# Selective-scan layers: where the decays and the states of a quarter of the units are kept

### Which function is being tuned?

```python
def _selective_scan(u, delta, A, Bm, Cm, D):
    def step(h, inp):
        u_t, d_t, b_t, c_t = inp
        dA = jnp.exp(d_t[:, :, None] * A)                         # decay
        h = dA * h + (d_t * u_t)[:, :, None] * b_t[:, None, :]    # scan; the right term is the drive
        y = jnp.einsum('bds,bs->bd', h, c_t)                      # product with c, sum over states
        return (h, y)
    ...
    return ys.transpose(1, 0, 2) + u * D

for i in range(DEPTH):      # 4 layers
    x = _mamba_layer(x, in_proj_w[i], conv_w[i], conv_b[i], x_proj_w[i], dt_proj_w[i], dt_proj_b[i], A_log[i], D[i], out_proj_w[i])
```

### What does the change do?

The decays of a unit whose product is GpSimd's are written into `state_g` (SBUF) and scanned there in place. The two PSUM buffers of `decay` then alternate among VectorE's own units only. The wait for GpSimd's previous product moves from the scan to the write of the decays.

```diff
+        held_by = lambda U: state_g if on_pool(U) else decay[:, by_dve(U) % 2, :]
...
-                if U >= 2:
-                    if on_pool(U - 2):
-                        act.wait_ge(s["scan_done"], U - 1)
-                    else:
-                        act.wait_ge(s["prod_v"], by_dve(U - 1))
+                if on_pool(U):
+                    if by_pool(U):
+                        act.wait_ge(s["prod_g"], by_pool(U))
+                elif by_dve(U) >= 2:
+                    act.wait_ge(s["prod_v"], by_dve(U) - 1)
                 p = U % UNITS
-                act.activation(decay[:, U % 2, :], delta_rep[:, r, :], ACT.Exp,
+                act.activation(held_by(U), delta_rep[:, r, :], ACT.Exp,
                                scale=neg_a[:, K // BATCH % 2, p:p + 1]).then_inc(s["exp_done"], 1)
...
-                    if on_pool(U):
-                        if by_pool(U):
-                            dve.wait_ge(s["prod_g"], by_pool(U))
-                        held = state_g
-                    else:
-                        held = decay[:, U % 2, :]
-                    dve.tensor_tensor_scan(held, decay[:, U % 2, :], drive[U % 3], 0.0, ALU.mult, ALU.add).then_inc(s["scan_done"], 1)
+                    held = held_by(U)
+                    dve.tensor_tensor_scan(held, held, drive[U % 3], 0.0, ALU.mult, ALU.add).then_inc(s["scan_done"], 1)
...
-                        dve.tensor_tensor(prod[:, U % RING_P, :], decay[:, U % 2, :], c_rep[:, sg, :], ALU.mult).then_inc(s["prod_v"], 1)
+                        dve.tensor_tensor(prod[:, U % RING_P, :], held, c_rep[:, sg, :], ALU.mult).then_inc(s["prod_v"], 1)
```

### Where does the old version spend its time?

How to read it: one execution, slowest core, us unless ns; L and a number is a source line. 1 busy time by engine, 2 the same in 40 slices (tenths; PEclk the granted TensorE clock), 3 DMA queues, 4 the chain that set the end, 5 groups by cost and what they waited for, 6 DMA issues and landing times.

```text
span 1887.8 us, 22636 instructions
## 1 busy us (share of the span) xinstructions
PE 1309.7 (69%) x7296; PEld 573.0 (30%) x7296; DVE 1378.6 (73%) x1769; ACT 887.2 (47%) x909; POOL 890.2 (47%) x478
## 2 busy tenths in 40 slices
PE   5578999999998899999473562835628346283433
PEld 3243333333334577676120110201102012020101
DVE  6486777777743423333199989899898998989997
ACT  2205555665664332332465373653735537355342
POOL 5410000000001000000198879887898888988985
PEclk9878999999999799998775675866758567586766
DMA  5550211220000000000442425224252241522420
GB/s 169 129 90 19 35 17 17 33 32 1 1 2 1 30 17 17 22 17 3 148 175 98 162 70 212 106 95 168 70 201 103 97 180 70 188 93 94 185 78 12
DMA packets 56668, 153.62 MB, mean 81 GB/s; under 512 B 8902, under 2 KB 16631, under 8 KB 56295
## 3 DMA queue, kind: packets, MB, share of 16 engines
q1 hardware_dynamic: 56602, 152.80, 25.0%
HBM read 127.80 MB, written 24.77 MB: 81 GB/s over the span
## 4 chain that ended last, share of the span: by engine, by line
DVE 13%; PE 12%; ACT 10%; issue 9%; POOL 8%; DMA 1%; SPq 0%; DVEq 0%; ACTq 0%; POOLq 0%
DVE m_decay L1526 8%; PE m_aside L1189 6%; POOL xn L1439 4%; DVE early L1526 3%; ACT m_decay L1385 2%; POOL early L1439 2%; DVE m_prod L1546 2%; PE m_aside L1224 1%; ACT L1385 1%; POOL m_prod L1449 1%; PE m_y L1247 1%; PE m_aside L1216 1%; POOL m_soft L1455 1%; PE m_y L1257 1%; PE m_aside L1197 1%
## 5 line engine op out<-in xcount | busy, mean ns | idle before, releaser
L1439 POOL TENSOR_TENSOR xn<-m_du_rep,m_b_rep 128x1024 f32<-128x1024 f32 x171 | 415.0, 2439 | 366.7 <-DMA m_du_rep<-du_scr 319.1
L1257 PE MATMUL m_y<-m_prod,m_ysel 128*32 128x512 f32 x1024 | 205.0, 943 | 373.8 <-DVE m_prod L1546 373.8
L1385 ACT ACTIVATE m_decay<-m_delta_rep,m_neg_a 128x1024 f32<-128x1024 f32 x256 | 284.9, 1117 | 351.7 <-DVE m_prod L1546 312.1
L628 ACT ACTIVATE c_probs<-c_pst 128x1024 f32<-128x1024 f32 x256 | 261.9, 1023 | 167.5 <-PE c_pst L517 167.5
L1526 DVE TENSOR_TENSOR_SCAN m_decay<-m_decay,xn 128x1024 f32<-128x1024 f32 x128 | 292.8, 2288 | 23.7 <-ACT m_decay L1385 20.7
L1546 DVE TENSOR_TENSOR m_prod<-m_decay,m_c_rep 128x1024 f32<-128x1024 f32 x192 | 234.7, 1223 | 28.9 <-PE m_y L1257 9.3
L657 DVE CUSTOM_DVE_ANT_0 c_junk<-c_pmax,c_window 128x512 bf16<-128x512 f32 x256 | 177.0, 691 | 98.9 <-PE c_pmax L470 91.2
L1439 POOL TENSOR_TENSOR early<-m_du_rep,m_b_rep 128x1024 f32<-128x1024 f32 x85 | 206.8, 2433 | 26.8 <-DVE m_decay L1526 20.3
L470 PE MATMUL c_pmax<-c_kpack,c_qpack 114*128 (+1 forms) x512 | 201.0, 401 | 24.8 <-DVE c_mx L657 14.5
L1257 PEld LDWEIGHTS m_y<-m_prod,m_ysel 128*32 128x32 f32 x1024 | 35.7, 147 | 537.5 <-DVE m_prod L1546 413.2
L660 DVE TENSOR_REDUCE c_mx<-c_pmax 128x1 f32<-128x512 f32 x256 | 176.1, 690 | 11.4 <-PE c_pmax L470 10.4
(11 more groups left out here) (169 smaller groups left out, 1541.3 us busy)
## 6 DMA issues: line engine op xcount, KB each, us to landing
m_delta_rep<-delta_scr SPq DMA_DIRECT2D x64, 512.0 KB, 7.2
m_du_rep<-du_scr SPq DMA_DIRECT2D x64, 512.0 KB, 8.1
m_b_rep<-bc_scr SPq DMA_DIRECT2D x32, 512.0 KB, 5.8
m_c_rep<-bc_scr SPq DMA_DIRECT2D x32, 512.0 KB, 6.5
delta_scr<-m_delta SPq DMA_DIRECT2D x16, 512.0 KB, 2.6
du_scr<-m_soft SPq DMA_DIRECT2D x16, 512.0 KB, 3.0
c_qpack<-parts_scr SPq DMA_DIRECT2D x72, 64.0 KB
c_kpack<-parts_scr SPq DMA_DIRECT2D x72, 64.0 KB
```

The costliest lines, as they stand in the source:

```text
L628: act.activation(probs[:, j % 8, :], pst[:, j % 2, :], ACT.Exp).then_inc(s["exp_done"], 1)
L1257: mm = pe.matmul(y[D_PER * j:D_PER * (j + 1), cut(n)], ysel[:, :], prod[:, (QUADS * Q + j) % RING_P, cut(n)], start=False, stop=True, skip ...
L1385: act.activation(decay[:, U % 2, :], delta_rep[:, r, :], ACT.Exp, scale=neg_a[:, K // BATCH % 2, p:p + 1]).then_inc(s["exp_done"], 1)
L1439: pool.tensor_tensor(drive[U % 3], du_rep[:, r, :], b_rep[:, sg, :], ALU.mult).then_inc(s["drive_done"], 1)
```

### How long did it take before?

| what | value |
|---|---|
| timed, median of 3 | 1880.98 us |
| profiled execution | 1889.6 us, span 1887.8 us |
| state-space layers | the last half of the span or so; mean busy shares there are DVE 9, POOL 8 to 9 tenths |
| busy, whole span | DVE 1378.6 us, PE 1309.7, POOL 890.2, ACT 887.2 |
| busy from 940 to 1887 us | DVE 864.08 us, POOL 800.73, PE 481.02, ACT 474.52 |
| scans on VectorE (L1526) | 256, of which 64 for GpSimd's units |

### Did it help?

Run time went up by 3.2%.

The changed kernel takes 1940.97 us, the median of 4 runs (1936.11 to 1958.88), and the kernel before took 1879.01 us on the same chip. The ratio is 1.0316, with a 95% interval of 1.0281 to 1.0351. It is slower by 62 us.

What follows compares the result with a forecast made beforehand. VectorE's pace gives way to GpSimd's 12.2 us plus a 2.29 us scan: 14.5 us per four units, 928 us for 64 groups against 820. With other work partly hidden, the stage gains 79 us: 1960 us, range 1920 to 2000.

Steps and rivals of the forecast that it cites:

- The main cause: State-space stage: 64 VectorE scans reading both operands from SBUF and GpSimd's instructions exclude each other; 88% chance of slower.
- Seeing it in the profile before: Trace before: VectorE instructions on two SBUF tiles beside GpSimd; a drive took 3.31 us for 2.44, another SBUF pair 7.77.
- The price of a group: Four units in the state-space stage: GpSimd's 12.2 us, then the scan keeping it out 2.29 us, 14.5 us in all.
- the block: GpSimd's one product and four drives per four units, 12.2 us; the scan wants to start after 10.5 us, waits for its end.
- Where the cost lands: State-space stage: each of 64 groups of four units takes 14.5 us, 928 us against 820 us.
- The freer ScalarE: ScalarE runs further ahead, removing VectorE's waits for decays, 20.7 us in one group of rows, off the new path.
- The sum: State-space stage: 928 us for 64 groups against 820, other work partly hidden; stage about 985 us, 79 us more.
- VectorE's new slack: VectorE's spare time in the state-space stage, into which additions, gates and weight work between units partly fit.
- the 907 us: State-space stage before the change: 820 us of groups, brought to about 907 us by additions, gates and weight work.
- GpSimd runs dry: State-space stage: a VectorE instruction on two SBUF tiles gets in only then, once in four units, after GpSimd's 12.2 us.

### Why was the prediction right, and which of its steps missed?

**The main cause.** The change makes 64 scans of VectorE read both operands from SBUF, and such a scan and GpSimd's multiplications exclude each other. The 64 scans cost 246.5 us in place of 146.0, and the kernel went from 1879.01 to 1940.97 us, a ratio of 1.0316 (1.0281 to 1.0351). Two experiments show it. With only the factor of these scans moved to SBUF, and the buffers and waits of before, the kernel took 1920.46 us where the kernel before took 1869.70. With GpSimd's drives cut to 16 of 1024 columns the changed kernel took 1853.01 us and the kernel before 1856.14; every one of these scans in the changed kernel then took 2.28 to 2.29 us.

**Seeing it in the profile before.** This step held. Other VectorE instructions with two SBUF inputs already stood between the scans: an addition that pushed a GpSimd drive from 2.4 to 3.31 us, and a multiplication of weights that took 7.77 us beside a busy GpSimd. The cut of the drives confirms the second: such multiplications took 7.92 us on the mean before and 1.21 us with it. So the exclusion already stretched these three instructions of the kernel before by 20 us. The Trainium skill, "SBUF — State Buffer", section "Who interferes with whom", says that a DVE instruction with two SBUF inputs contends with a GpSimd instruction that reads SBUF, and that issue order decides who blocks. By that rule, the traces agree in both directions: a GpSimd drive that came second took 3.31 us, and a scan that came second took 3.38 us.

**The price of a group.** The prediction took each group of four units to cost GpSimd's block of one product and four drives, 12.2 us, and then the scan, 14.5 us in all. The size of the block was a little off. In an undisturbed stretch GpSimd's instructions start 2.3 to 2.4 us apart though each is shown as up to 2.46 us long. In one group of the changed kernel the block lasted 11.8 us, and the next block began 14.1 us after the first had begun. The Trainium skill, "Perfetto Trace Analysis", section "GPSIMD Engine Instruction", advises to time these instructions by the start-to-start spacing and not by the reported duration. This case agrees: adding mean durations gave 12.2 us for a block that lasts 11.8, though a few of the drives behind that mean were stretched, as the one of 3.31 us.

The mechanism was at best half of it. In the changed kernel 60 of the 64 scans started while a GpSimd instruction ran, and in 36 of the 60 GpSimd had not paused before that instruction, as the prediction has it. But with 2.2 us of GpSimd's work taken out of each group, by cutting the drive of the second unit to 16 of 1024 columns, these scans kept a median of 3.37 us, and the kernel took 1909.09 us where the kernel before took 1882.73; the block would have left no wait and some 1860. In 48 of the 55 scans that met a GpSimd instruction there, GpSimd had paused before it. With the third unit's drive cut the median was 2.28 us. That drive waits for a buffer until the scan just ahead is done. VectorE then does one product, 1.2 us, before it wants to start the scan with two SBUF operands, and finds the drive under way. As an estimate from rows, this gives 12.8 us of VectorE's own work in a group plus 1.2 us, 14.0 in all, and the block gives 11.8 plus 2.3, 14.1. The last group of a pass took 13.99 us. The two limits lie so close together that a price reckoned from the block alone came near the measured one, which is luck.

**Where the cost lands.** The prediction charged every group alike. A pass is 8 groups, and by the distances between the starts of their scans, over the second to the seventh pass, it grew by 6.1 us. Of these, 3.8 are in the one group with GpSimd's extra products (`du_of`), where the scan takes 7.5 to 7.9 us in these six passes. Groups 3, 4 and 5 of the pass grew by 0.1 us at most or shrank, although their scans are 1.1 to 1.3 us longer. In groups 3 and 5 VectorE waited for decays before the change, and in group 4 for a buffer of its products, and the longer scan takes the place of that wait. Cutting the third unit's drive took 39.1 us off the scans as against cutting the second's, and waits for decays took back 21.1 us of it: 35.9 us, against 14.8. The times of the two (1901.80 and 1909.09 us, ratios 1.0122 and 1.013) can't be told apart.

**The freer ScalarE.** The prediction said that the change lets ScalarE run further ahead and so removes VectorE's waits for decays. That is wrong as a mechanism. The waits fell from 38.5 to 13.6 us in the changed kernel, but with GpSimd's drives cut they were 37.2 us with the new buffers and 33.3 us with the old. With the old buffers and only the factor moved they fell to 16.7 us. They fall because VectorE is late, and the buffers give nothing that can be measured. The wait for GpSimd's product that moved from VectorE to ScalarE is free too: added alone it gave 1873.38 us beside 1869.70.

**The sum.** The prediction added 79 us and it is 62, or 53.8 by the profiled spans. Its terms were 108 us for the 64 groups (928 less 820), less some 29 us of other work that was to fit into VectorE's new slack. No row gives the 29, nor the 907 us from which the sum started: the stage of the state-space layers runs from 941 us to the end at 1888, 947 us. That the time fell well inside the range is thus partly luck. By VectorE's account of the profile it is 100.5 us of longer scans, less 8.9 us on the three multiplications of weights, which meet GpSimd at a better moment (4.97 us each in place of 7.92), less 24.9 us of waits for decays, less 9.3 us of waits for the products' buffers, less 3.6 us of smaller terms: 53.8 us of span. The step that was mis-sized is the slack: what the waits and the other instructions gave back is 47 us and not 29.

### What carries over to other kernels?

Before an operand of a VectorE instruction moves from PSUM to SBUF, look in the trace for a VectorE instruction that already reads two SBUF tiles beside a busy GpSimd, and read how long it and its neighbour took. Then ask which VectorE instruction frees the buffer that GpSimd waits for: if the buffer comes free a microsecond before the instruction with two SBUF inputs is due, that instruction has to sit out the rest of what GpSimd then starts, however idle GpSimd was before. Price the stretch group by group, since where VectorE already waits for something else the longer instruction costs nothing, and where GpSimd has extra work it costs several times the mean.

### What did the runs show of the hardware that was not expected?

A blocked VectorE scan is not always let in between two GpSimd instructions, nor always kept out. In the changed kernel the scan at 1280.63 was passed over at the boundaries of 1281.59 and 1283.90. With the factor alone moved to SBUF, the scan in the same place of the pass got in at the first boundary. This is the timeline of that run:

```profile
1268.47 2.36 POOL L1441 TENSOR_TENSOR early<-m_du_rep,m_b_rep 128x1024 f32<-128x1024 f32 x1
...
1269.91 3.07 DVE L1533 TENSOR_TENSOR_SCAN early<-m_fixed,xn 128x1024 f32<-128x1024 f32 x1
...
1270.80 4.33 POOL L1457 TENSOR_TENSOR m_soft<-m_delta,m_xc 128x1024 f32<-128x1024 f32 x1
```

The drive ends at 1270.83, the scan 2.15 us later at 1272.98, and it is GpSimd's extra product that takes 4.33 us. In all seven passes that have the extra products these scans took 2.7 to 3.1 us in that run and 7.5 to 7.9 us in the changed kernel. That is 4.7 to 4.8 us a pass and 33 us in seven, as much as the difference between the 69 us by which the 64 scans are longer in that run and the 100 us in the changed kernel. Part of it came back there: VectorE waited 13.1 us for drives, which stand behind the longer extra product, against 2.2 us in the changed kernel. That VectorE gets in only when GpSimd runs dry, as the prediction said, is thus too strong. What decides at the boundary was not settled: both scans were waiting there for the last 0.9 to 1.0 us of a drive, and no run changed only that.

The part of the change beyond the operand (1940.97 us against the 1920.46 us of another chip, ratios 1.0316 and 1.028) is inside the intervals, and no run settles whether it is anything at all.
